# Every second head's score stacks in the other half of the partitions, two heads' scores issued together

## The edit

Where a stack has at most 64 rows, the tiles of queries and keys get 128 partitions, and the stacks of the heads with an odd slot lie at partitions 64 to 111 in place of 0 to 47. In the linear attention the scores of two heads are issued together every second step, key tile by key tile and head by head within a tile; they signal once, by two. They run two heads ahead. The first attention, with 72 rows, keeps its order; the softmax attention (`yh`) gets the new places but keeps its order.

```diff
+        self.pairs = rows <= P // 2
+        self.q = ph.sb("q", [P if self.pairs else rows, R, S], BF16)
+        self.k = ph.sb("k", [P if self.pairs else rows, R, S], BF16)
...
+    def stack(self, tile, r):
+        at = P // 2 * (r % 2) if self.pairs else 0
+        return tile[at:at + self.rows, r, :]
...
-            def scores(pe, i, u, n):
-                hl.wait_loaded(pe, i, u)
-                pe.wait_ge(read, BASE + n - 1)
+            def scores(pe, i, us, n):
+                for u in us:
+                    hl.wait_loaded(pe, i, u)
+                    pe.wait_ge(read, BASE + n + u - us[0] - 1)
                 for J in range(NT):
-                    m = pe.matmul(sc[u % 2][:, DIAG[J]:DIAG[J] + S - J * P], hl.k[:, u % R, J * P:(J + 1) * P],
-                                  hl.q[:, u % R, J * P:], start=True, stop=True)
-                m.then_inc(scored, 1)
+                    for u in us:
+                        m = pe.matmul(sc[u % 2][:, DIAG[J]:DIAG[J] + S - J * P], hl.stack(hl.k, u % R)[:, J * P:(J + 1) * P],
+                                      hl.stack(hl.q, u % R)[:, J * P:], start=True, stop=True)
+                m.then_inc(scored, len(us))
...
                     t = u + AHEAD
-                    if not last or t < UT:
-                        scores(pe, i + t // UT, t % UT, UT * i + t)
+                    if hl.pairs:
+                        if u % 2 == 0 and (not last or u + 2 < UT):
+                            scores(pe, i + (u + 2) // UT, ((u + 2) % UT, (u + 2) % UT + 1), UT * i + u + 2)
+                    elif not last or t < UT:
+                        scores(pe, i + t // UT, (t % UT,), UT * i + t)
                     hl.context(pe, i, u, UT * i + u, w[:, u % R, :], [(masked, UT * i + u + 1)] * NT, summed)
```

More of the change, by code:

```diff
@@ L430, in __init__ @@
         self.net, self.rows, self.queries, self.keys = ph.net, rows, queries, keys
-        self.q = ph.sb("q", [rows, R, S], BF16)
-        self.k = ph.sb("k", [rows, R, S], BF16)
+        self.pairs = rows <= P // 2
+        self.q = ph.sb("q", [P if self.pairs else rows, R, S], BF16)
+        self.k = ph.sb("k", [P if self.pairs else rows, R, S], BF16)
         self.v1 = ph.sb("v1", [P, R, NT, VW])
@@ L454, in turn @@
                     sp.wait_ge(scored, BASE + n - R + 1)
-                sp.dma_start(self.q[:, r, :], self.queries[bass.ds(n, 1), :, :]).then_inc(self.loaded[r], 16)
-                sp.dma_start(self.k[:, r, :], self.keys[bass.ds(n, 1), :, :]).then_inc(self.loaded[r], 16)
+                sp.dma_start(self.stack(self.q, r), self.queries[bass.ds(n, 1), :, :]).then_inc(self.loaded[r], 16)
+                sp.dma_start(self.stack(self.k, r), self.keys[bass.ds(n, 1), :, :]).then_inc(self.loaded[r], 16)
                 if r == R - 1 and before is not None:
@@ L554, in step @@
                     t = u + AHEAD
-                    if not last or t < UT:
-                        scores(pe, i + t // UT, t % UT, UT * i + t)
-                    hl.context(pe, i, u, UT * i + u, w[:, u % R, :], [(masked, UT * i + u + 1)] * NT, summed)
-                for u in range(AHEAD):
-                    scores(pe, 0, u, u)
+                    if hl.pairs:
[3 more added lines that the diff above has]
+                        scores(pe, i + t // UT, (t % UT,), UT * i + t)
+                    hl.context(pe, i, u, UT * i + u, w[:, u % R, :], [(masked, UT * i + u + 1)] * NT, summed)
+                if hl.pairs:
+                    scores(pe, 0, (0, 1), 0)
+                else:
+                    for u in range(AHEAD):
+                        scores(pe, 0, (u,), u)
                 with pe.Fori(0, N // UT - 1) as i:
@@ L1335, in scores @@
                     pe.wait_ge(found, BASE + NT * (n - 1) + (x + 1 if x != 1 else 3))
-                    m = pe.matmul(sc[:, at:at + width], hl.q[:, u % R, I * P:width], hl.k[:, u % R, 0:width],
+                    m = pe.matmul(sc[:, at:at + width], hl.stack(hl.q, u % R)[:, I * P:width], hl.stack(hl.k, u % R)[:, 0:width],
                                   start=True, stop=True)
```

## The computation

```python
q = feature_map(q); k = feature_map(k)          # elu(x) + 1, (b, 16, 512, 8)
kv_cum = jnp.cumsum(jnp.einsum('bhtd,bhte->bhtde', k, v), axis=2)
numerator = jnp.einsum('bhtd,bhtde->bhte', q, kv_cum)
denominator = jnp.einsum('bhtd,bhtd->bht', q, jnp.cumsum(k, axis=2))
out = numerator / jnp.maximum(denominator, EPS)[..., None]
```

## The kernel as it stood

| | before |
|---|---|
| median of 3 runs | 5230.61 us (5228.91 to 5233.07) |
| span of the profiled execution, first to last instruction | 5223.1 us |
| TensorE matmul busy | 4259.4 us, 82% of the span |
| TensorE weight load busy | 2619.2 us, 50% |
| VectorE, ScalarE, GpSimd busy | 2321.2, 1589.9, 897.6 us |
| scores of `lh`, first to last matmul start | 3135.7 to 3503.3 us |
| mean granted TensorE clock over the span | 0.840 |

### Profiler output for the unedited kernel

How to read it: one execution, slowest core, us unless ns; L and a number is a source line. 1 busy time by engine, 2 the same in 40 slices (tenths; PEclk the granted TensorE clock), 3 DMA queues, 4 the chain that set the end, 5 groups by cost and what they waited for, 6 DMA issues and landing times. The chain is left out here.

```text
span 5223.1 us, 95069 instructions
## 1 busy us (share of the span) xinstructions
PE 4259.4 (82%) x30488; PEld 2619.2 (50%) x30488; DVE 2321.2 (44%) x6173; ACT 1589.9 (30%) x2684; POOL 897.6 (17%) x1890
## 2 busy tenths in 40 slices
PE   2199885789999999999997849984887699994788
PEld 1033342556665555555664323334886255553787
DVE  3255465444444444444444750005443467765443
ACT  2144412333333333333332124430111156661111
POOL 2133212000000000000000123322443300001443
PEclk9999976677777777777778869995998799995899
DMA  3321113210000000001100041111000211111000
GB/s 86 81 59 56 54 32 134 55 20 13 13 13 13 14 13 13 13 14 21 16 13 23 21 147 43 40 37 33 2 2 22 84 30 28 28 27 39 2 2 17
DMA packets 166992, 179.38 MB, mean 34 GB/s; under 512 B 26020, under 2 KB 140838, under 8 KB 166312
## 3 DMA queue, kind: packets, MB, share of 16 engines
q1 hardware_dynamic: 166696, 174.93, 13.2%
HBM read 96.18 MB, written 78.64 MB: 33 GB/s over the span
## 5 line engine op out<-in xcount | busy, mean ns | idle before, releaser
L1592 PE MATMUL rh_po<-rh_w,rh_v 128*32 128x512 f32 x1024 | 550.1, 641 | 7.7 <-DVE rh_w L1662 0.9
L1685 DVE CUSTOM_DVE_ANT_0 rh_ss<-rh_sc,rh_bf 128x512 f32<-128x512 f32 x512 | 334.9, 687 | 190.7 <-PE rh_sc L1574 190.7
L1582 PEld LDWEIGHTS rh_tr<-idf,rh_ss 128*128 128x128 f32 x2048 | 243.7, 153 | 308.6 <-issue 306.7
L1726 ACT COPY rh_w<-rh_tr 128x512 f32<-128x512 f32 x256 | 149.8, 585 | 801.3 <-PE rh_tr L1582 801.3
L1582 PE MATMUL rh_tr<-idf,rh_ss 128*128 128x128 f32 x2048 | 347.6, 307 | 26.6 <-issue 26.6
L1773 POOL COPY rh_v<-V 128x32 f32 (+1 forms) x128 | 26.4, 209 | 1817.0 <-PE rh_po L1592 1816.9
L1730 ACT ACTIVATE rh_ss<-rh_ss,rh_nm 128x512 f32<-128x512 f32 x512 | 327.3, 713 | 9.6 <-DVE rh_nm L1691 9.6
L492 PE MATMUL yh_po<-yh_w,yh_v 128*32 128x512 f32 (+3 forms) x1024 | 299.3, 436 | 0.0
L492 PE MATMUL mh_po<-mh_w,mh_v 128*32 128x512 f32 (+3 forms) x1024 | 298.7, 437 | 0.0
L492 PE MATMUL lh_po<-lh_w,lh_v 128*32 128x512 f32 (+3 forms) x1024 | 298.4, 437 | 0.0
L575 DVE TENSOR_SCALAR mh_c<-mh_sc 128x1280 f32<-128x1280 f32 x128 | 190.8, 1492 | 234.8 <-PE mh_sc L547 233.5
(11 more groups left out here) (432 smaller groups left out, 8532.8 us busy)
## 6 DMA issues: line engine op xcount, KB each, us to landing
mh_q<-QM SPq DMA_DIRECT2D x128, 72.0 KB
mh_k<-KM SPq DMA_DIRECT2D x128, 72.0 KB
QM<-ma_qpart SPq DMA_DIRECT2D x48, 128.0 KB, 2.3
rh_q<-QS SPq DMA_DIRECT2D x16, 384.0 KB
rh_k<-KS SPq DMA_DIRECT2D x16, 384.0 KB
lh_q<-QS SPq DMA_DIRECT2D x128, 48.0 KB, 1.7
lh_k<-KS SPq DMA_DIRECT2D x128, 48.0 KB, 1.8
yh_q<-QS SPq DMA_DIRECT2D x128, 48.0 KB, 1.7
```

Of the source, the lines that this page charges most:

```text
L1582: m = pe.transpose(tr[J % 2][:, I * P:(I + 1) * P], ss[:, b % R, I, J * P:(J + 1) * P], net.idf[:, :])
L1592: pe.matmul(po[b // U][VW * (b % U):VW * (b % U + 1), :], v1[:, b, J, :], w[:, J, :], start=J == 0, stop=J == NT - 1).then_inc(summed, 1)
L1685: v.tensor_tensor_reduce(ss[:, x, I, :], sc[I % 2][:, :], bf[:, I * S:(I + 1) * S], 1.0, -3e38, ALU.add, ALU.max, mx[:, x, I:I + 1]).then_ ...
L1726: a.copy(w[:, J, :], tr[1][:, :]).then_inc(weighed[1], 1)
```

## Timing with the edit

Run time went down by 1.6%.

The changed kernel takes 5145.19 us (median of 4 runs, 5143.37 to 5146.23), the kernel before 5229.76 us on the same chip: a ratio of 0.9836, 95% interval 0.9823 to 0.985.

A forecast was written before the change was run, and what follows sets the result against it. TensorE was taken as the limit in the linear attention; overlapping scores in 64 pairs would save 64 x 0.56 = 36 us, with products and softmax attention adding nothing, giving 5195 us, between 5183 and 5219 us.

The forecast's parts named there:

- TensorE is the limit there: Linear attention: matmuls busy for all 300.00 of 300 us at clock 1.00, so what TensorE saves comes off the end.
- The products take the other 2.28 us and are not touched: Linear attention: of a head's 2.92 us, scores take 0.64 us; the products with the values keep their 2.28 us.
- the first projections: Matmuls on rows 0 to 31 and 32 to 63 start at 71.67 and 71.69, so such matmuls run side by side.
- A pair of score blocks about 0.72 us: Linear attention scores: loads mostly overlap, a pair takes about 0.72 us in place of 1.28, gaining 64 x 0.56 = 36 us.
- the best case of the sum: Linear attention: a pair of score blocks takes 0.64 us in place of 1.28, gaining 64 x 0.64 = 41 us.
- eight weight loads would stay in line: Linear attention scores: a pair's eight loads, in line, take 0.98 us and set the pace; gain only 64 x 0.30 = 19 us.
- The wait for two copied heads should not bite: Linear attention: ScalarE needs 137.29 of 300 us and 4.56 us of products lie between pairs, so its copies cause no wait.
- The softmax attention gains nothing: Softmax attention: only its stacks move, with transposes and products still between heads, so no gain.

## Review

### Why the prediction was wrong

The direction and the stage were right, the size was not: 36 us were forecast, 84.6 us came (5145.19 against 5229.76 us, ratio 0.9836, interval 0.9823 to 0.985).

**Main cause.** TensorE ran two heads' matmuls side by side in two places, where the forecast had one: in the scores, which lie in different rows of the array (36 us of the stage), and in the products with the values, which lie in different columns (39 us). The change is one of place and one of order, and the order acts on more than the scores. With two heads' scores issued together, two heads' products with the values stand next to each other too. They write to neighbouring groups of 32 output partitions, so they use different columns of the array, and the second head's first passes run beside the first head's last ones. That gives about as much as the scores' overlap in rows. Runs that left out one of the overlaps or both show it. Per pair of heads, by starts in the timelines; in the order "pairs" two heads' scores are issued together, and "halves" means that the two heads' stacks lie in different halves of the rows:

| order | rows of a pair's scores | columns of its products | scores us | products us | pair us | stage us | median us |
|---|---|---|---|---|---|---|---|
| before | same | neighbouring groups, apart in time | 2 x 0.64 | 2 x 2.28 | 5.84 | 374.4 | 5229.76 to 5231.21 |
| pairs | same | same group | 1.19 | 4.42 | 5.61 | 365.5 | 5220.57 |
| pairs | halves | same group | 0.65 | 4.42 | 5.07 | 329.1 | 5186.49 |
| pairs | same | neighbouring groups | 1.19 | 3.81 | 5.00 | 325.7 | 5183.5 |
| pairs (the change) | halves | neighbouring groups | 0.65 | 3.80 | 4.45 | 289.7 | 5145.19 |

The 1.39 us of a pair are 0.23 us of borders, the places where TensorE goes over from scores to products or back (a pair has two fewer), 0.54 us of row overlap and 0.62 us of column overlap. By the length of the stage in the traces, from the first score to the last product, the borders gave 8.9 us, the rows 36.4 us more and the columns another 39.4 us: together the 84.7 us. In the runs' times, against before on the same chip: the order with neither overlap gained 10.1 us, row halves added to that 34.6 us (44.7 - 10.1), neighbouring column groups 37.6 us (47.7 - 10.1). Together 82.3 of the 84.6 us.

**"TensorE is the limit there": right.** Matmuls were busy for 300.00 of 300 us before and for 200.00 of 200 us after, at a granted clock of 1.00 in both, and what TensorE saved came off the end: the stage went from 374.4 to 289.7 us, 84.7 us less.

**"The products take the other 2.28 us and are not touched": the step that failed.** Their instructions are the same, but their neighbours changed. A pair's products went from 4.56 to 3.80 us; 64 x 0.76 = 49 us were missing from the sum, which had put this term at nothing. With a pair's products put into one column group they took 4.42 us, and the kernel 5186.49 us: 0.62 of the 0.76 us are the columns, the other 0.14 us went with the borders. The lines at hand had the clue: a product is of shape 128*32, so it uses 128 rows and 32 columns of the array, and the code moves it by 32 partitions from head to head. The kernel before even showed the overlap: its last four heads' products, with no scores left between them, took 6.94 us in place of 4 x 2.28 = 9.12 us. The prediction had read from the first projections that matmuls on different rows start 0.02 us apart; it asked that question of the scores alone. The Trainium skill, page "TensorEngine Tiling (Array Packing)", section "Key Properties", says that different tiles of the array can load weights and multiply in parallel, and that a change of the tiling mode drains the engine. The trace agrees with the first (the score pair at 0.65 us, the product pair at 3.80 us); the 0.23 us that went with two borders fit the second, though no run shows that it is a drain.

**"A pair of score blocks about 0.72 us": right in kind, a little slow.** It took 0.65 us, all but the best case of the sum (0.64 us), and gave 64 x 0.63 = 40 us where 36 were forecast. The fear that eight weight loads would stay in line came to nothing: from the first to the end of the last the eight take 0.49 us in the change, as the four did before.

```profile
3302.67 0.49 PEld L556 LDWEIGHTS lh_sc<-lh_q,lh_k 48*128 48x128 bf16 x8 [0.20 <-issue]
```

With both heads in the same rows and the same order, the eight took 1.08 us:

```profile
3301.04 1.08 PEld L556 LDWEIGHTS lh_sc<-lh_q,lh_k 48*128 48x128 bf16 x8 [0.20 <-issue]
```

With the row halves, loads and matmuls overlap alike.

**"The wait for two copied heads should not bite": right.** In the whole stage TensorE waited for ScalarE's copies once, for 2.50 us ahead of the second pair, where it had waited 0.40 us before; after that scores and products follow each other without a gap. ScalarE was busy for 119.20 of 200 us.

**"The softmax attention gains nothing": right.** Its scores took 526.7 us from first to last start before and after. In the linear attention, too, the new places with the old order were worth nothing: 5234.38 against 5231.21 us, a ratio of 1.0003 (0.9993 to 1.0012).

**The range** reached down to 5183 us, 47 us below the kernel before, little more than the 41 us that the scores alone could give at best. It left no room for a second effect of the order, although the order was half of the change.

### What to carry to other kernels

When a change moves the order of matmuls on a full TensorE, ask of every matmul that gets a new neighbour whether the two use different rows or different columns of the array, not only of those that the change is about. Small operands placed in different parts of the array gain nothing until they are issued next to each other, and work that is already in different column groups can be waiting for a better order alone: here the order with the old stack places took 5183.5 us against 5231.21 us.

### What the runs showed of the hardware

- A matmul for another part of the array can start before matmuls that precede it in the program. In the timeline of the changed kernel the second head's first pass (width 512) starts at 3304.85, the first head's second pass of width 256 at 3305.06 and its first of width 128 at 3305.28. With a pair's scores issued head by head (all four matmuls of the first head, then the four of the second), the second head's first matmul also started beside the first head's, ahead of three that precede it, and a pair took 0.66 us. The Trainium skill, page "TensorE: Matmul & The Clock Gate", section "The mechanism", says that matmuls start and end strictly in program order; these starts differ, and the measurement decides.
- The products run ahead of three passes too (the one of width 256 that starts at 3304.84 is in turn), and not of more: the first 1.5 us of a pair's products (3303.32 to 3304.85) are the first head's alone, and only the first 0.65 us of the second head's run beside them. Why it stops there is open; no run alternated the products of two heads.
